# A fused cross-attention kernel: the last two thirds of Wq in one transfer, ahead of the second batch's x

## The edit

Wq's pieces 1 and 2 are loaded by one `dma_start` of 352 KB instead of two of 176 KB; it stands where piece 1 stood, so piece 2 now comes ahead of batch 1's `xT`. Both share one semaphore: piece 1's use waits for both pieces. All else stays.

```diff
-    s.wq_loaded = [sem(f"wq_loaded{k}") for k in range(NX)]
+    s.wq_loaded = [sem(f"wq_loaded{k}") for k in range(2)]
...
             sp.dma_start(m.wq[:, 0, :], wq[:, 0, :]).then_inc(s.wq_loaded[0], 16)
             sp.dma_start(m.xT[:, 0, :, :], xT[0]).then_inc(s.xT_loaded[0], 16)
-            sp.dma_start(m.wq[:, 1, :], wq[:, 1, :]).then_inc(s.wq_loaded[1], 16)
+            sp.dma_start(m.wq[:, 1:NX, :], wq[:, 1:NX, :]).then_inc(s.wq_loaded[1], 16)
             sp.dma_start(m.xT[:, 1, :, :], xT[1]).then_inc(s.xT_loaded[1], 16)
-            sp.dma_start(m.wq[:, 2, :], wq[:, 2, :]).then_inc(s.wq_loaded[2], 16)
             sp.dma_start(m.const[:, :], const).then_inc(s.const_loaded, 16)
             sp.dma_start(m.xT[:, 2, :, :], xT[2]).then_inc(s.xT_loaded[2], 16)
...
             def finish_queries(n):
-                pe.wait_ge(s.wq_loaded[NX - 1], 16)
+                pe.wait_ge(s.wq_loaded[1], 16)
```

## What the kernel has to compute

```python
query = hidden_states @ Wq
hs = _mha(query, enc @ Wk, enc @ Wv)                  # A: attention over the context
ca_q1 = jnp.einsum('btc,th->bch', ca, Wq_ca)[:, indices, :]
ca_hs1 = _mha(ca_q1, residual, residual)              # B: attention over x itself
ca_q2 = ca_hs1 @ Wq
ca_hs2 = _mha(ca_q2, ca @ Wk_ca, ca @ Wv_ca)          # C: attention over the 4 tokens
out = (hs + ca_hs2) @ Wout + b_out + residual
```

## Where the time went without the edit

| | before |
|---|---|
| time, median of 2 runs | 66.01 us |
| the profiled execution: time, span of its slowest core | 65.99 us, 64.2 us |
| spans of the 8 cores | 62.8, 62.9, 64.2, 63.4, 63.5, 63.5, 64.0, 62.9 us |
| TensorE (PE) busy | 58.3 us, 91% of the span |
| VectorE, ScalarE, GpSimd busy | 46.1, 37.8, 27.4 us |
| chain of waits | PE 68%, DMA 8%, issue 7%, DVE 7% |

### Profiler output for the unedited kernel

The page is one execution under the profiler, slowest core; times in us unless marked ns, Lnnn a source line. Parts: engine busy times, 40 slices in busy tenths (PEclk is TensorE's granted clock), DMA queues, the critical chain, the costliest instruction groups (busy, mean ns, idle before and its releaser), DMA issues.

```text
span 64.2 us, 1688 instructions; the slowest of 8 cores (62.8 to 64.2 us)
## 1 busy us (share of the span) xinstructions
PE 58.3 (91%) x602; PEld 45.1 (70%) x602; DVE 46.1 (72%) x128; ACT 37.8 (59%) x90; POOL 27.4 (43%) x46
## 2 busy tenths in 40 slices
PE   3994799899999999999999999999999999999820
PEld 2760563356948574699888799998798998986710
DVE  4000023679973999899799999699999995798940
ACT  5300000888999759896295874854799779623300
POOL 4983000078002924255607865059355696520000
PEclk9999999999999999999999999999999999999999
DMA  0898899999999700004163000200000000200022
GB/s 0 219 162 215 221 292 272 288 232 324 286 310 323 271 20 0 0 7 176 36 203 108 0 0 25 88 0 0 0 5 0 0 10 0 102 10 0 0 98 106
DMA packets 4560, 7.08 MB, mean 110 GB/s; under 512 B 1080, under 2 KB 2872, under 8 KB 4552
## 3 DMA queue, kind: packets, MB, share of 16 engines
q1 hardware_dynamic: 4552, 6.97, 37.4%
HBM read 5.99 MB, written 0.98 MB: 109 GB/s over the span
## 4 chain that ended last, share of the span: by engine, by line
PE 68%; DMA 8%; issue 7%; DVE 7%; ACT 3%; POOL 2%; SPq 1%; POOLq 0%; ACTq 0%
DMA wq<-in_wq 8%; PE b_bank L664 7%; PE t_bank L703 6%; PE b_bank L672 5%; PE r L513 5%; PE s_bank L694 5%; PE r L563 3%; PE a_bank L720 3%; PE r L503 2%; PE r L749 2%; PE a_bank L593 2%; PE b_bank L593 2%; PE a_bank L576 2%; PE s_bank L628 2%; PE r L504 2%
## 5 line engine op out<-in xcount | busy, mean ns | idle before, releaser
L453 POOL TENSOR_TENSOR p_lo<-pA,p_hi 124x512 f16<-124x512 f32 x8 | 9.4, 1176 | 7.9 <-ACT p_hi L921 5.0
L416 POOL TENSOR_TENSOR c_l<-cT,c_h 128x256 fp32r<-128x256 f32 x2 | 1.5, 733 | 12.1 <-ACT c_h L861 12.1
L1068 DVE CAST c_hi<-c_raw 128x128 bf16<-128x128 f32 (+1 forms) x2 | 0.6, 290 | 7.6 <-DMA c_raw<-in_c_rows 7.6
L513 PE MATMUL r<-wq,xT 128*128 128x352 f32 x8 | 4.8, 753 | 1.3 <-DMA wq<-in_wq 1.3
L861 ACT ACTIVATE m_parts<-r 128x96 bf16<-128x96 f32 x2 | 0.5, 241 | 8.9 <-PE r L520 8.9
L913 ACT ACTIVATE pB<-t_bank 128x512 f32<-128x512 f32 x8 | 4.4, 593 | 1.9 <-PE t_bank L650 1.8
L1121 DVE TENSOR_REDUCE maxB<-s_bank 128x4 f32<-128x512 f32 x8 | 5.3, 684 | 0.3 <-PE s_bank L628 0.2
L1121 DVE TENSOR_REDUCE maxA<-s_bank 128x4 f32<-128x496 f32 x8 | 5.1, 669 | 0.2
L1154 DVE TENSOR_TENSOR shift<-s_bank,maxA 128x496 f32<-128x496 f32 x8 | 5.2, 666 | 0.0
L703 PE MATMUL t_bank<-ident,shift 128*124 128x128 f32 x32 | 4.9, 280 | 0.0
L921 ACT ACTIVATE p_hi<-t_bank 124x512 f16<-124x512 f32 x8 | 4.8, 602 | 0.0
(11 more groups left out here) (186 smaller groups left out, 192.2 us busy)
## 6 DMA issues: line engine op xcount, KB each, us to landing
x<-in_x SPq DMA_DIRECT2D x4, 256.0 KB, 8.6
xT<-in_xT SPq DMA_DIRECT2D x4, 192.0 KB, 5.2
out<-y SPq DMA_DIRECT2D x4, 160.0 KB, 1.8
wq<-in_wq SPq DMA_DIRECT2D x3, 176.0 KB, 5.0
cT<-in_cT SPq DMA_DIRECT2D x2, 256.0 KB, 6.6
wqT<-in_wqT SPq DMA_DIRECT2D x1, 512.0 KB, 6.8
wout<-in_wout SPq DMA_DIRECT2D x1, 480.0 KB, 8.1
vw<-vw_parts SPq DMA_DIRECT2D x3, 160.0 KB, 3.6
```

Source lines behind the costliest of these rows:

```text
L453: g.tensor_tensor(m.p_lo[0:SE, u, :, :], m.pA[0:SE, u, :, :], m.p_hi[0:SE, u, :, :], ALU.subtract).then_inc(s.p_split, 1)
L513: mm(q_bank[b][:, 0:H + HT], m.xT[:, b, k, :], m.wq[:, k, :], start=(k == 0), stop=False)
```

## Expected

The prediction took the first transfers to bound the kernel until about 10 us and TensorE from there. 66.0 us plus 0.4 to 0.6 us of later queries, a little of it absorbed, gave 66.5 us, range 65.7 to 67.5.

## Measured

New time over old: 1.022, so slower.

The changed kernel takes 67.73 us, the median of 11 runs (66.91 to 68.79), against 66.10 us for the kernel before beside it (10 runs, 65.95 to 69.42). Some runs of either kernel are in a slower state; times here are medians of all runs, and the ratios with an interval are of the fast runs alone. The ratio is 1.022, with a 95% interval of 1.0185 to 1.026: the changed kernel is slower, and whether by more than 2% is open, as the interval holds 2%. The forecast was 66.5 us, 65.7 to 67.5.

What follows compares the result with a forecast made beforehand.

Steps and rivals of the forecast that it cites:

- bound by the first transfers until about 10 us: Whole kernel: first transfers bound it until about 10 us, then TensorE to the end, 91% busy with hardly a gap.
- a shift of the queries reaches the end: Work behind the query projections: nearly all depends on the queries, so most of the 0.4 to 0.6 us reaches the end.
- the pair, Wq's second and third parts, lands 0.6 us later: Batch 0's second matmul, core 2: pair lands near 7.3 us, not 6.70; TensorE resumes 0.6 us later, or 0.4.
- the one on the clock: Early query projections: a longer gap may make other cores miss the 2.4 GHz rise; core 2 already has and sets the time.
- rising to the upper level during its six instructions: Core 7 before: six instructions took 2.01 us, read as going from 1.2 to 2.4 GHz in this stretch.
- a case in which the clock of the same core 2 rises later still: Core 2's query projections: clock rises later by half the 3.44 us stretch, adding 1.7 us: 68.2 us, over 2% slower.

## Review

### Why the prediction was wrong

The main cause of the 2.2%: Wq's third part, 176 KB that TensorE does not need yet, now moves ahead of batch 1's x and holds back the use of the second part as well, since both share a semaphore. TensorE sits idle for longer near 5 to 8 us, and on more of the cores its clock then falls to, or stays at, the 1.2 GHz level for the query projections: on six of the eight in one profiled execution and on four in another, against one before; all later work follows them, and the slowest core sets the time. With sixteen matmuls on zeros in the gap, the same loads and a start 0.2 us later, the changed kernel took 66.06 us beside 67.81 us without them and 65.99 us for the kernel before, all on one chip.

What the forecast said, step by step:

- That the work is bound by the first transfers until about 10 us and by TensorE from there held, and so did that a shift of the queries reaches the end: on the slowest core batch 2's first matmul came 2.61 us later, and so did the last addition. But not every later start is such a shift. On core 5 of one execution, whose clock stayed high, a start 1.04 us later (6.96 beside 5.92 us) was gone by the transposes of the queries (11.39 beside 11.40 us), because before the change a wait for x (0.75 us) and six slower instructions (2.42 beside 2.01 us) had taken that time.
- That the pair, Wq's second and third parts, lands 0.6 us later than the second part alone did was half of the truth. It was read from one core, the one that waited longest for that part and for which the next transfers came close behind. In the mean of the eight cores the second part landed at 5.90 us before and the pair at 7.09 us after, and the second matmul started at 6.04 and at 7.28 us: 1.24 us for 176 KB more, which comes to an estimated 145 GB/s while all cores load. The Trainium skill, in DMA: Bandwidth & Descriptors, section Why a DMA increments its semaphore by 16 and not by 1, says that a transfer is spread over up to 16 engines that finish independently and that only the full count means that all has landed; the traces agree in so far as TensorE of core 4 sat idle until 8.34 us for the whole pair, while the second matmul started at 5.66 us in the mean of the cores when the second part was a transfer of its own in the same place. No row shows the single engines.
- The step that failed was the one on the clock: other cores might miss the rise, but core 2 has missed it already and it sets the time, so the clock adds nothing in the likeliest case. The time is the slowest of eight in each execution, and the change makes the gap longer in the mean of them. Cores with a mean granted clock of 0.974 or less, those whose clock fell back, were 35 of 96 after and 19 of 48 in a second measurement, against 6 of 136 and 4 of 56 before. That cores at the upper level fall back, the forecast had not thought of at all. And on the slowest core the low stretch lasted further: six instructions in 3.86 us and the third part's four in 1.47 us, where the slowest core before had 3.44 and 0.79 us. The forecast also read core 7 before as rising to the upper level during its six instructions; its clock record begins at 4.91 us and all six ran at the upper level (2.01 us).
- The forecast priced a case in which the clock of the same core 2 rises later still at 68.2 us and kept it in the 17% for slower. A longer low stretch on the slowest core is what came, but mostly on other cores than core 2, and in the usual execution and not in the rare one.

How the cost splits, as an estimate: with ten matmuls on zeros in the gap of both kernels, no core had a mean granted clock of 0.974 or less, and the changed one took 65.99 us (65.77 to 66.98), the one before 65.58 us (65.25 to 66.18), 4 runs each. So the later landing is worth about 0.4 us. The rest of the 1.6 to 1.8 us, 1.2 to 1.4 us, is then the clock. The two need not add up exactly: with sixteen matmuls in its gap the changed kernel got 1.75 of its 1.82 us back, as the kernel before has slow clocks of its own at times.

The Trainium skill, in TensorE: Matmul & The Clock Gate, section Part 1: The HAM clock gate, says that the throttled state is the default and that activity releases it. By that rule work in the wait, if only matmuls on zeros, should keep the upper level; the trace agrees (on one core 3.71 us for six instructions behind 2.44 us of idle time, on another, with ten matmuls on zeros in the wait, 2.03 us behind 0.44 us of idle time).

The joint transfer is not needed for the loss. With three transfers apart but the third part ahead of batch 1's x the kernel took 67.36 us, beside 66.60 us, and 15 of 32 core spans had a mean granted clock of 0.974 or less, beside 4 of 56: TensorE waited there for x, up to 1.92 us. With the loads as before and only the joint wait it took 68.62 us. With three transfers and the third part moved ahead, that part landed at 7.29 us in the mean of the cores; the joint transfer landed at 7.09, 7.20 and, on the same chip, 7.29 us. So no effect of the rows of twice the length or of the missing issue on the landing shows. What they are worth in time of the kernel was not tried; in the 0.4 us they are mixed with the order.

### What to carry to other kernels

Order the loads by the next use of the engine that is waiting, and do not put bytes of later use ahead of them to save an issue: 176 KB made the next landing 1.2 us later here, at the start, when all cores load. A wait of TensorE early in this kernel was priced twice, once in itself and once in the clock behind it, and in a kernel on eight cores it is the chance that any one of them pays which counts, so read every core's timeline and clock. Where such a wait can't be avoided, matmuls on zeros in it are cheap: sixteen of them took the changed kernel from 67.81 to 66.06 us. Whether they help where the wait is short is not shown: with ten of them the kernel before took 65.58 us (65.25 to 66.18, 4 runs) beside 66.60 us (65.39 to 68.66, 7 runs) without.

### What was not expected of the hardware

- The gap that lowers the clock need not be one long one. A core with gaps of 0.64, 1.14 and 0.32 us fell to the lower level, another of the same execution kept the upper one with a gap of 1.79 us. With the third part alone moved ahead, a core kept it even through gaps of 1.15 and 1.92 us. The same program so has cores of 63.0 and of 65.6 us in one execution.
- The granted clock in the profile does not always show the lower level. Core 4 after reads 1.00 from 8.3 to 12.2 us, though its clock record begins only with the rise at 13.57 us. In that stretch six instructions took 3.86 us, 0.64 each, while core 7 before did its six in 2.01 us. The row, with eight instructions that overlap the stretch of 3.90 us:

```profile
8.30:12.20 3.90, 3.86 (x8) 1.92 (x8) 0.85 (x3) 0.00 (x0) 0.00 (x0) 1.00 0.99 307
```

  The durations of one form of instruction are the surer sign, and counts of cores by a mean granted clock of 0.974 or less are lower bounds.
- Matmuls on zeros while the loads run did not hold the loads up to speak of: the pair landed at 7.29 us in the mean of the cores with ten of them and at 6.88 us with sixteen, against 7.09 and 7.20 us in two executions without.
